# A selective-scan kernel on 8 cores: B spread by an fp32 matmul, C by DMA, silu from the table, and matmuls of zeros

## The chip, the cores and the metric

The kernel runs on the 8 cores of one Trainium2 chip, each with its own TensorE (PE), VectorE (DVE), ScalarE (ACT), GpSimd (POOL) and a queue SP that issues DMAs. Cores 0 to 3 are one die, 4 to 7 the other. There are four images and two cores to an image; both compute the whole scan and each gives half of the image out, one of them on the turned image. The metric is the device time of the slowest core in microseconds.

## The reference

What is computed, cut to what matters (x is 4 x 96 x 64 x 64 in fp32; patches of 8 x 8 pixels are independent sequences of L = 64; DN = 192 channels, N = 16 states, K = 4 directions, DT_R = 6):

```
h = layernorm(silu(instance_norm(x))) in 8 x 8 patches
xc, z = split(h @ in_proj_w)
xc = silu(conv3x3_depthwise(xc) + conv_b)
xs = [xc, xc transposed, and both reversed]                  # K = 4
dts, Bs, Cs = split(x_proj_w[k] @ xs[k])                      # 6 + 16 + 16 rows
delta = softplus(dt_w[k] @ dts + dt_b[k]);  A = -exp(A_logs)
for l in range(L):                                            # for each state n
    h = h * exp(delta_l * A) + (delta_l * u_l) * B_l
    y_l = sum over n of h * C_l
y = layernorm(sum of the four y, put back, + D * xs) * silu(z) @ out_proj_w
out = x + alpha * (silu(...) + y)
```

Behind it come a sparse 25 x 25 convolution on four channels and two layers of linear attention and a quantised feed-forward ("the token part").

## The kernel before, in words

`space_block` computes the scan part. An image is 8 chunks of 8 rows, 512 pixels (T = 512, eight patches) each. The 192 channels by 16 states of a direction are laid on 128 partitions as 8 pairs of states (NPAIRS = 8) by 3 tiles of 64 channels: a partition holds one channel and one of two states. A chunk is therefore 4 x 8 = 32 steps (NS), one for a direction and a pair, and each step covers 128 x 3 x 512 elements. A loop of 8 x 32 = 256 steps is run by every engine on its own, `main(c, s)`, with semaphores between them. In step s:

- TensorE spreads row C of the pair over the partitions, into `c_bank` (L394), by a bf16 matmul with the selector `sel_b`. So that nothing of fp32 is lost, the 128 projected rows lie in `rows` as the sum of three bf16 parts. It folds the two states and all pairs into `y_a` and `y_b` (`add`, L425; fp32, three steps behind, LAG = 3, and for the third tile two steps together on odd steps). Then `choose_b` (L411) spreads row B of step s+1 into `b_bank`, once VectorE has done its drive of step s. All of this is in order.
- ScalarE computes `decay` = exp(delta * A) of step s+1 in three activations (L579; two places, RING = 2, so it may begin when scan s-1 is done), and copies `c_bank` to one of three places of `c_all` (L586).
- VectorE multiplies delta * u (in `dd`) with B into `drive` (L748, PSUM; two instructions) and scans (L761; two instructions, 1024 and 512 elements).
- GpSimd multiplies the scanned states with C (L852, 1536 elements), which is what `add` waits for.

Work that comes once a chunk is put between steps by `STEPS_OF`, written out by hand: for each engine the step behind whose main work a part is done. `chunk_of` says for which chunk: parts "prep" and the first two "dt" are for the next chunk (mean and variance for the one after), "post" for the one before. Parts of "prep" are mean and variance of the layer norm, the convolution with the input projection folded in (CONV_A, CONV_B, nine taps in three parts, L466), ranks (RANK) and rows of B and C (PROJ), and the two gates. They share the PSUM bank `work`: `take_bank` lets TensorE wait until the reader before has read it. A silu (L600 to L605) is a copy, exp(-x), ln(1 + .), exp(-.) on ScalarE, all from one table, and a product on GpSimd (for the convolutions two products, by rows and turned by columns, L877 and L884). PROJ is split into `parts` by ScalarE (L625, L628), VectorE (`rest`, kept in `yln`, L780) and GpSimd (L890), and copied to `rows` by 12 DMAs of 32 KB a chunk (L328). Six "dt" units a chunk make delta and delta * u (six activations from L649, four products on GpSimd) in `stage`, from where SP copies each by four DMAs of 256 KB to `dd` (L342). "post" takes `y` out (JOIN), norms it (L509 to L515, L786, L792), gates it and projects it out (L522 to L525, L797). START is the same work for chunk 0 ahead of the loop.

SP issues all DMAs, in an order of its own written after the waits they need. `token_block`, about a tenth of the time, begins when the scan part has ended and isn't changed.

## Time and profile before

| | |
|---|---|
| median of 3 runs | 1626.41 us (1626.22 to 1642.85) |
| the profiled execution | 1625.25 us, span of its slowest core 1623.5 us (cores 1615.9 to 1623.5) |
| busy, share of the span | VectorE 87%, GpSimd 78%, TensorE 75% (pipelined), ScalarE 62% |
| mean granted TensorE clock | 0.789 to 0.798 of 2.4 GHz on the eight cores |
| DMA | 65.72 MB, queue time 17.5% of 16 engines |
| matmuls / activations / GpSimd instructions | 3330 / 1703 / 573 |

The profile is of core 7, the slowest. Times in it are from the span's start. TensorE's clock has two levels in it, granted 0.50 (1.2 GHz) and 1.00 (2.4 GHz); a figure between them is the mean over a stretch. An fp32 matmul stands in it as two records. In brackets behind a row of the timeline is the idle time of that engine ahead of it and what ended it.

### The profile page before, as it was taken

The numbers are of one execution on the slowest core, as the hardware profiler recorded it, in microseconds if no ns is written. First come the engines' busy times: TensorE is split into PE (matmuls) and PEld (weight loads), VectorE is DVE, ScalarE is ACT, GpSimd is POOL, SyncE is SP. The second block draws the span as 40 slices with busy tenths as digits, with TensorE's granted clock in tenths as the row PEclk, the third lists the DMA queues.
The fourth block names the chain that finished last, engine by engine and source line by source line (L and its number), as shares of the span: only waits on it lengthen the run. The fifth ranks groups of instructions, "written<-read, shape, count | busy, mean of one in ns | idle before, by whom it ended". The sixth has DMA issues, their size and how long they took to land. (4 is left out here: it accounts for less than half of the span.)

```text
span 1623.5 us, 12406 instructions; the slowest of 8 cores (1615.9 to 1623.5 us)
## 1 busy us (share of the span) xinstructions
PE 1218.7 (75%) x3330; PEld 327.2 (20%) x3330; DVE 1416.4 (87%) x1266; ACT 1006.0 (62%) x1703; POOL 1267.0 (78%) x573
## 2 busy tenths in 40 slices
PE   4677778877877787877877788778877676662986
PEld 1122112211221121211221122112211111110432
DVE  2199999999999999999999999999999999934374
ACT  3476667666566757675766666667676665422583
POOL 3289998989799989988898888998989888631352
PEclk9678768886888678877987788877886876765997
DMA  5212121212112212121121212121212121002000
GB/s 143 57 36 52 31 55 34 52 26 59 35 33 48 46 28 52 26 59 39 29 49 31 67 27 52 32 55 34 52 26 59 34 41 38 1 5 56 1 1 20
DMA packets 28544, 65.72 MB, mean 40 GB/s; under 512 B 7701, under 2 KB 12153, under 8 KB 28346
## 3 DMA queue, kind: packets, MB, share of 16 engines
q1 hardware_dynamic: 28474, 64.93, 17.5%
q8 instruction: 27, 0.44, 0.1%
q14 instruction: 43, 0.35, 0.1%
HBM read 8.81 MB, written 2.55 MB: 7 GB/s over the span
## 5 line engine op out<-in xcount | busy, mean ns | idle before, releaser
L852 POOL TENSOR_TENSOR hs<-hs,c_all 128x1536 f32<-128x1536 f32 x256 | 882.7, 3448 | 160.3 <-DVE hs L761 142.3
L761 DVE TENSOR_TENSOR_SCAN hs<-decay,drive 128x1024 f32<-128x1024 f32 (+1 forms) x512 | 866.6, 1731 | 0.8 <-ACT decay L579 0.8
L579 ACT ACTIVATE decay<-dd,a_neg 128x504 f32<-128x504 f32 x768 | 491.9, 703 | 309.4 <-DVE hs L761 309.0
L748 DVE TENSOR_TENSOR drive<-dd,b_bank 128x1024 f32<-128x1024 f32 (+1 forms) x512 | 461.0, 944 | 16.5 <-PE b_bank L411 16.0
L425 PE MATMUL y_a<-hs,fold 128*64 128x512 f32 x1024 | 356.2, 782 | 4.3 <-POOL hs L852 3.9
L411 PE MATMUL b_bank<-rows,sel_b 96*128 96x512 bf16 x256 | 119.4, 467 | 233.7 <-DVE drive L748 231.2
L425 PE MATMUL y_b<-hs,fold 128*64 128x512 f32 x512 | 186.1, 816 | 0.0
L394 PE MATMUL c_bank<-rows,sel_b 96*128 96x512 bf16 x256 | 117.7, 460 | 68.3 <-ACT c_all L586 65.5
L586 ACT ACTIVATE c_all<-c_bank 128x512 f32<-128x512 f32 x256 | 147.6, 576 | 16.8 <-PE c_bank L394 16.6
L466 PE MATMUL work<-pad,w_tap 97*128 97x512 f32 x270 | 155.2, 722 | 2.9 <-POOL pad L861 2.9
L411 PEld LDWEIGHTS b_bank<-rows,sel_b 96*128 96x128 bf16 x256 | 25.3, 99 | 525.8 <-DVE drive L748 452.9
L425 PEld LDWEIGHTS y_a<-hs,fold 128*64 128x64 f32 x1024 | 58.8, 157 | 119.7 <-issue 106.5
L466 PEld LDWEIGHTS work<-pad,w_tap 97*128 97x128 f32 x270 | 62.1, 231 | 65.3 <-issue 64.1
L425 PEld LDWEIGHTS y_b<-hs,fold 128*64 128x64 f32 x512 | 48.2, 181 | 110.6 <-issue 108.6
L498 PE MATMUL work<-dts,w_dt 32*128 32x512 f32 (+1 forms) x96 | 68.2, 797 | 2.7 <-DVE yln L780 1.5
L394 PEld LDWEIGHTS c_bank<-rows,sel_b 96*128 96x128 bf16 x256 | 25.9, 101 | 213.9 <-ACT c_all L586 144.3
L649 ACT ACTIVATE ex<-work 128x512 f32<-128x512 f32 x48 | 28.4, 592 | 58.8 <-PE work L498 32.8
L898 POOL TENSOR_TENSOR low<-low,ex 128x512 f32<-128x512 f32 x46 | 58.3, 1268 | 1.0
L906 POOL TENSOR_TENSOR stage<-stage,xs 128x512 f32<-128x512 f32 x46 | 58.7, 1275 | 0.0
L903 POOL TENSOR_TENSOR stage<-stage,low 128x512 f32<-128x512 f32 x46 | 58.5, 1272 | 0.0
L900 POOL TENSOR_TENSOR stage<-lg,stage 128x512 f32<-128x512 f32 x46 | 58.4, 1270 | 0.0
L1369 POOL TENSOR_TENSOR xa<-xa,tok_rs 96x512 f32<-96x512 f32 x16 | 20.7, 1297 | 44.3 <-ACT tok_rs L1298 44.3
(182 smaller groups left out, 1121.5 us busy)
## 6 DMA issues: line engine op xcount, KB each, us to landing
dd<-stage SPq DMA_DIRECT2D x192, 256.0 KB, 4.4
rows<-parts SPq DMA_DIRECT2D x96, 32.0 KB, 1.9
image<-in_x SPq DMA_DIRECT2D x4, 384.0 KB, 7.4
act_scratch<-hs SPq DMA_DIRECT2D x1, 1536.0 KB, 7.9
hact<-act_scratch SPq DMA_DIRECT2D x8, 192.0 KB, 2.6
hprep<-act_scratch SPq DMA_DIRECT2D x7, 192.0 KB, 2.4
strips<-field_scratch SPq DMA_DIRECT2D x4, 286.0 KB, 5.3
tokens_out<-tok_out SPq DMA_DIRECT2D x4, 192.0 KB, 2.2
```

The lines of the kernel that those rows point to most:

```text
L394: pe.matmul(c_bank[:, :], sel_b[:, NPAIRS + n, :], rows[:, k, :], start=True, stop=True).then_inc(c_ready, 1)
L411: pe.matmul(b_bank[:, :], sel_b[:, n, :], rows[:, k, :], start=True, stop=True).then_inc(b_ready, 1)
L425: return pe.matmul(dst, fold[:, :], src, start=s < 1 + (t == TILES - 1), stop=t < TILES - 1 and s == NS - 1, skip_group_check=True)
L466: i = pe.matmul(bank[:, :], w_tap[:, t, m, :], pad[:, :, m // 3:m // 3 + PS, m % 3:m % 3 + PS], start=m == 0, stop=m == 8)
L498: pe.matmul(work[:, :], w_dt[ranks, v, :], dts[ranks, :], start=True, stop=True).then_inc(dt_full, 1)
L579: i = act.activation(dst[:, :, lo:hi], src[:, :, lo:hi], ACT.Exp, scale=a_neg[:, k, t, n:n + 1])
L586: act.activation(c_all[:, at(c, NS, s) % CRING, :], c_bank[:, :], ACT.Copy).then_inc(c_copied, 1)
L748: dve.tensor_tensor(drive[:, tiles, :], dd[:, place_no(c, k) % PLACES, tiles, 1, :], b_bank[:, :].rearrange("p (o t) -> p o t", o=1).broad ...
L761: dve.tensor_tensor_scan(dst, dec, drv, 0.0, ALU.mult, ALU.add).then_inc(scan_done, 1)
L852: pool.tensor_tensor(r, r, c_all[:, at(c, NS, s) % CRING, :].rearrange("p (o t) -> p o t", o=1).broadcast_to([128, TILES, T]), ALU.mult).t ...
L903: pool.tensor_tensor(tile[:, 0, :], tile[:, 0, :], low[:, n % 2, :], ALU.add).then_inc(dt_pool, 1)
L906: pool.tensor_tensor(tile[:, 1, :], tile[:, 0, :], xs[:, c % 2, 2 if kind else k % 2, :], ALU.mult).then_inc(dt_pool, 1)
```

## The change

C no longer goes through TensorE and ScalarE: PROJ is copied once as fp32 to `proj`, SP stores it to DRAM (`crow`), and in each step two DMAs of 128 KB read one row each, broadcast over 64 partitions, into one of four places of `c_all` (CRING = 4). B is spread by an fp32 matmul of 32 rows with a selector `sel`, straight from `proj`, so the split in three parts and its DMAs, and `rest` on VectorE, are gone. Silu is one function of ScalarE with a table load before and one after it, and it writes `xs` and `gate` itself, so GpSimd's six products are gone. The convolutions are in five parts of two, two, two, one and two taps, and are written to the bank `spare`, which was `c_bank`; parts are moved by a step or so. SP's work is now in `STEPS_OF` too, between the loads of C. In steps whose own work is short, by a count of passes made when the program is built (`fills`), TensorE multiplies zeros in bf16 (512 columns each) and adds them to `y_a`: by that table none to nine a step, 134 in a chunk. (In chunk 0 they begin at step 4.)

```diff
-CRING = 3
+CRING = 4
...
-TAPS_OF = ((0, 1, 2), (3, 4, 5), (6, 7, 8))
+TAPS_OF = ((0, 1), (2, 3), (4, 5), (6,), (7, 8))
...
-        ("dt", 2): (0,), ("prep", CONV_A): (1, 2, 3), ("post", JOIN): (3,), ("dt", 3): (5,), ("post", 0): (6,),
-        ("dt", 4): (8,), ("post", 1): (9,), ("prep", CONV_B): (11, 12, 13), ("dt", 5): (15,),
-        ("prep", RANK): (18,), ("prep", PROJ): (19,), ("dt", 0): (20,), ("dt", 1): (22,),
+        ("dt", 2): (0,), ("prep", CONV_A): (0, 1, 2, 3, 4), ("post", JOIN): (3,), ("dt", 3): (5,), ("post", 0): (6,),
+        ("dt", 4): (8,), ("post", 1): (9,), ("prep", CONV_B): (7, 8, 10, 11, 12), ("dt", 5): (14,),
+        ("prep", RANK): (17,), ("prep", PROJ): (18,), ("dt", 0): (20,), ("dt", 1): (22,),
         ("prep", GATE_A): (24,), ("prep", GATE_B): (25,), ("prep", MEAN): (26,), ("prep", VAR): (28,), ("post", 2): (30,),
     },
     "scalar": {
-        ("dt", 2): (0,), ("post", JOIN): (2, 3), ("prep", CONV_A): (4,), ("dt", 3): (5,), ("post", 0): (7,),
-        ("dt", 4): (8,), ("post", 1): (10, 11), ("prep", CONV_B): (14,), ("dt", 5): (15,),
-        ("prep", RANK): (18,), ("prep", PROJ): (19, 20), ("dt", 0): (21,), ("dt", 1): (23,),
+        ("dt", 2): (0,), ("post", JOIN): (2, 3), ("prep", CONV_A): (5,), ("dt", 3): (5,), ("post", 0): (7,),
+        ("dt", 4): (8,), ("post", 1): (10, 11), ("prep", CONV_B): (13,), ("dt", 5): (15,),
+        ("prep", RANK): (17,), ("prep", PROJ): (18,), ("dt", 0): (21,), ("dt", 1): (23,),
         ("prep", GATE_A): (24,), ("prep", GATE_B): (25,), ("prep", MEAN): (27,), ("prep", VAR): (29,),
     },
     "vector": {
-        ("dt", 0): (None,), ("dt", 1): (None,), ("post", 0): (6,), ("post", 1): (10,), ("prep", PROJ): (19,),
+        ("dt", 0): (None,), ("dt", 1): (None,), ("post", 0): (6,), ("post", 1): (10,),
         ("prep", MEAN): (26,), ("post", 2): (31,),
     },
     "gpsimd": {
-        ("dt", 2): (1, 1, 2, 3), ("prep", CONV_A): (5, 5), ("dt", 3): (6, 6, 7, 8), ("dt", 4): (9, 9, 10, 11),
-        ("post", 1): (12, 13), ("prep", CONV_B): (15, 15), ("dt", 5): (16, 16, 17, 18),
-        ("prep", PROJ): (21,), ("dt", 0): (22, 22, 23, 24), ("dt", 1): (24, 24, 25, 26), ("prep", GATE_A): (27,),
-        ("prep", GATE_B): (28,), ("prep", VAR): (30,),
+        ("dt", 2): (1, 1, 2, 3), ("dt", 3): (6, 6, 7, 8), ("dt", 4): (9, 9, 10, 11), ("post", 1): (12, 13),
+        ("dt", 5): (16, 16, 17, 18), ("dt", 0): (22, 22, 23, 24), ("dt", 1): (24, 24, 25, 26), ("prep", VAR): (30,),
+    },
+    "sync": {
+        ("late", 0): (3,), ("prep", MEAN): (4,), ("dt", 2): (7,), ("dt", 3): (12,), ("dt", 4): (15,), ("dt", 5): (22,),
+        ("prep", PROJ): (23,), ("dt", 0): (28,), ("dt", 1): (30,),
     },
 }
 PARTS = {engine: sorted(((step, what, n, part) for (what, n), steps in places.items() for part, step in enumerate(steps) if step is not None),
                         key=lambda place: place[0]) for engine, places in STEPS_OF.items()}
 
+
+
+OWN, KEEP, ROOM = 10.5, 19, 22
+PASSES = {("prep", RANK): 8, ("prep", PROJ): 8, ("post", 0): 8, ("post", 1): 8, ("post", 2): 12}
+
+
+def passes(what, n, part):
+    return 4 * len(TAPS_OF[part]) if what == "prep" and n in (CONV_A, CONV_B) else PASSES.get((what, n), 4)
+
+
+def fills():
+
+    left, out = 0, []
+    for s in range(NS):
+        work = left + OWN + sum(passes(what, n, part) for step, what, n, part in PARTS["tensor"] if step == s)
+        out.append(max(0, math.ceil(KEEP - work)))
+        left = max(0, work - ROOM)
+    return out
+
+
+FILL = fills()
...
-        sel_b = sb("sel_b", [96, N, 128], BF16)
+        sel = sb("sel", [128, NPAIRS, 128])
...
+        zeros = sb("zeros", [128, 2], BF16)
...
-        pre = sb("pre", [128, 2, T])
-        sig = sb("sig", [128, 2, T])
...
-        parts = sb("parts", [128, 3, T], BF16)
-        rows = sb("rows", [96, K, T], BF16)
+        proj = sb("proj", [128, 2, T])
...
-        c_bank = ps("c_bank", [128, T])
+        spare = ps("spare", [128, T])
...
-            return c_bank if c == 0 and n in (CONV_B, RANK) else work
+            return spare if n == CONV_B or (n == CONV_A if c else n == RANK) else work
...
-            def copy_rows(c, directions):
-
-                sp.wait_ge(prep_pool, at(c, PP, POOL_LOW))
-                sp.sem_inc(unit_seen, 1)
-                for k in directions:
-                    if c:
-                        sp.wait_ge(c_ready, at(c - 1, NS, NPAIRS * (k + 1)))
-                    for part in range(3):
-                        sp.dma_start(rows[32 * part:32 * part + 32, k, :],
-                                     parts[32 * k:32 * k + 32, part, :]).then_inc(rows_copied[k], 16)
+            def store_c(c):
+
+                sp.wait_ge(prep_act, at(c, PA, ACT_PROJ))
+                if c >= 2:
+                    sp.wait_ge(weighted, at(c - 2, NS, NS))
+                sp.dma_start(d["crow"][c % 2], proj[:, c % 2, :]).then_inc(crow_out, 16)
+
+            def load_c(c, s):
+
+                k, n = STEPS[s]
+                slot, turn = at(c, NS, s) % CRING, at(c, NS, s) // CRING
+                if turn:
+                    sp.wait_ge(weighted, at(c, NS, s - CRING + 1))
+                if s == 0:
+                    sp.wait_ge(crow_out, 16 * (c + 1))
+                for half in range(2):
+                    row = 32 * k + N + half * NPAIRS + n
+                    sp.dma_start(c_all[half * DB:(half + 1) * DB, slot, :],
+                                 d["crow"][c % 2, row:row + 1, :].broadcast_to([DB, T])).then_inc(c_loaded[slot], 16)
...
+            def main(c, s):
+                if s is not None:
+                    load_c(c, s)
+
+            def work_part(what, c, n, part):
+                if what == "late":
+                    store(c)
+                    load_post(c + 1)
+                elif what == "dt":
+                    copy_unit(c, n)
+                elif n == MEAN:
+                    load_prep(c)
+                else:
+                    store_c(c)
+
+            run("sync", main, work_part, start=[("prep", 1, MEAN), ("prep", 0, PROJ), ("dt", 0, 0), ("dt", 0, 1)])
+            if chunks > 1:
+                store(chunks - 2)
+                load_post(chunks - 1)
...
-                k, n = STEPS[s]
                 if not (c or s):
                     pe.wait_ge(setup_dve, 9)
                     choose_b(0, 0)
-                if s or c:
-                    pe.wait_ge(c_copied, at(c, NS, s))
-                pe.matmul(c_bank[:, :], sel_b[:, NPAIRS + n, :], rows[:, k, :], start=True, stop=True).then_inc(c_ready, 1)
+                if s > LAG or (c and s < LAG):
+                    fill(FILL[s - 1])
                 if s >= LAG:
                     add(c, s - LAG)
                 elif c:
@@ -402,13 +425,21 @@
                 elif c + 1 < chunks:
                     choose_b(c + 1, 0)
 
+            def fill(n):
+
+                nothing = zeros[:, 0:1]
+                for _ in range(n):
+                    pe.matmul(y_a[:, :], nothing.broadcast_to([128, 128]), nothing.broadcast_to([128, T]), start=False, stop=False,
+                              skip_group_check=True)
+
             def choose_b(c, s):
                 k, n = STEPS[s]
                 if s or c:
                     pe.wait_ge(driven, at(c, NS, s))
-                if n == 0:
-                    pe.wait_ge(rows_copied[k], at(c, ROWS, ROWS))
-                pe.matmul(b_bank[:, :], sel_b[:, n, :], rows[:, k, :], start=True, stop=True).then_inc(b_ready, 1)
+                if s == 0:
+                    pe.wait_ge(prep_act, at(c, PA, ACT_PROJ))
+                ranks = slice(32 * k, 32 * k + 32)
+                pe.matmul(b_bank[:, :], sel[ranks, n, :], proj[ranks, c % 2, :], start=True, stop=True).then_inc(b_ready, 1)
...
-                        take_bank(prep_act, at(c, PA, act_silu(t) - 2), bank=bank)
+                        take_bank(prep_act, at(c, PA, act_silu(t)), bank=bank)
...
-            def copy_c(c, s):
-                if s >= CRING or c:
-                    act.wait_ge(weighted, at(c, NS, s - CRING + 1))
-                act.wait_ge(c_ready, at(c, NS, s + 1))
-                act.activation(c_all[:, at(c, NS, s) % CRING, :], c_bank[:, :], ACT.Copy).then_inc(c_copied, 1)
-
             def silu(c, i):
 
                 t, m = i % 2, DB if i == 3 else DA
                 n = (CONV_A, CONV_B, GATE_A, GATE_B)[i]
                 bank = bank_of(c, n)
                 act.wait_ge(prep_full, at(c, USES, n + 1))
-                if i >= 2:
-                    act.wait_ge(prep_pool, at(c, PP, pool_conv(i - 2)))
-                elif i == 0 and c:
-                    act.wait_ge(prep_pool, at(c - 1, PP, POOL_GATES))
-                elif i == 1 and c >= 2:
-                    act.wait_ge(post_full, at(c - 2, 3, 2))
-                act.activation(pre[0:m, t, :], bank[0:m, :], ACT.Copy).then_inc(prep_act, 1)
-                act.activation(sig[0:m, t, :], bank[0:m, :], ACT.Exp, scale=-1.0).then_inc(prep_act, 1)
-                act.wait_ge(prep_act, at(c, PA, act_silu(i) - 2))
-                act.activation(sig[0:m, t, :], sig[0:m, t, :], ACT.Ln, bias=1.0).then_inc(prep_act, 1)
-                act.wait_ge(prep_act, at(c, PA, act_silu(i) - 1))
-                act.activation(sig[0:m, t, :], sig[0:m, t, :], ACT.Exp, scale=-1.0).then_inc(prep_act, 1)
+                if c >= 2:
+                    act.wait_ge(*((dt_pool, at(c - 2, NV * DT_POOL, NV * DT_POOL)) if i < 2 else
+                                  (post_pool, at(c - 2, GATED, GATED))))
+                act.preload_act_table_set("silu_and_others")
+                if i < 2:
+                    by_rows, by_cols = (slice(0, DB), slice(DB, 128)) if t else (slice(0, 128), slice(0, 128))
+                    act.activation(xs[by_rows, c % 2, 2 * t, :], bank[by_rows, :], ACT.Silu).then_inc(prep_act, 1)
+                    act.activation(xs[by_cols, c % 2, 1 + t, :].rearrange("p (w j i) -> p w i j", w=NP, j=PS),
+                                   bank[by_cols, :].rearrange("p (w i j) -> p w i j", w=NP, i=PS), ACT.Silu).then_inc(prep_act, 1)
+                else:
+                    act.activation(gate[0:m, c % 2, t, :], bank[0:m, :], ACT.Silu).then_inc(prep_act, 1)
+                act.preload_act_table_set("natural_log_exp_and_others")
...
-                elif n == PROJ and part == 0:
+                elif n == PROJ:
                     act.wait_ge(prep_full, at(c, USES, PROJ + 1))
-                    if c:
-                        for k in range(K):
-                            act.wait_ge(rows_copied[k], at(c - 1, ROWS, ROWS))
-                    act.activation(parts[:, 0, :], work[:, :], ACT.Copy).then_inc(prep_act, 1)
-                elif n == PROJ:
-                    act.wait_ge(prep_dve, at(c, PD, DVE_REST))
-                    act.activation(parts[:, 1, :], rest[:, :], ACT.Copy).then_inc(prep_act, 1)
+                    if c >= 2:
+                        act.wait_ge(b_ready, at(c - 2, NS, NS))
+                        act.wait_ge(crow_out, 16 * (c - 1))
+                    act.activation(proj[:, c % 2, :], work[:, :], ACT.Copy).then_inc(prep_act, 1)
...
-                    dve.tensor_tensor(rest[:, :], work[:, :], parts[:, 0, :], ALU.subtract).then_inc(prep_dve, 1)
...
-                pool.wait_ge(c_copied, at(c, NS, s + 1))
+                pool.wait_ge(c_loaded[at(c, NS, s) % CRING], 32 * (at(c, NS, s) // CRING + 1))
...
-                    pool.tensor_tensor(gate[0:m, c % 2, t, :], pre[0:m, t, :], sig[0:m, t, :], ALU.mult).then_inc(prep_pool, 1)
...
-                        pool.tensor_tensor(xs[by_rows, c % 2, 2 * t, :], pre[by_rows, t, :], sig[by_rows, t, :],
-                                           ALU.mult).then_inc(prep_pool, 1)
...
-                        pool.tensor_tensor(xs[by_cols, c % 2, 1 + t, :].rearrange("p (w j i) -> p w i j", w=NP, j=PS),
-                                           grid(pre[by_cols, t, :]), grid(sig[by_cols, t, :]), ALU.mult).then_inc(prep_pool, 1)
...
-                    pool.tensor_tensor(parts[:, 2, :], rest[:, :], parts[:, 1, :], ALU.subtract).then_inc(prep_pool, 1)
```

Not shown are the semaphore counts that follow from it, buffers that are separate now (`ysq`), waits that name the new producers (`prep_act` for `prep_pool`), and the selector's layout.

## Rows read from the trace of the kernel before

**Rows 1.** Windows: us, busy us of each engine (instructions), granted clock, DMA share, GB/s.

```profile
592.80:763.30 170.50, 135.60 (x365) 34.57 (x364) 165.27 (x136) 113.88 (x196) 151.58 (x67) 0.79 0.19 42
```

**Rows 2.** Groups of VectorE by line: count, busy us, mean ns, idle before.

```profile
L761 DVE TENSOR_TENSOR_SCAN hs<-decay,drive 128x1024 f32<-128x1024 f32 (+1 forms) x512 | 866.6, 1731 | 0.8 <-ACT decay L579 0.8
...
L780 DVE TENSOR_TENSOR yln<-work,parts 128x512 f32<-128x512 f32 x8 | 5.3, 666 | 38.2 <-PE work L489 38.2
```

**Rows 3.** Timeline, VectorE: start, us, instruction; the loop's ends and one step.

```profile
81.30 1.83 DVE L748 TENSOR_TENSOR drive<-dd,b_bank 128x1024 f32<-128x1024 f32 x2 [3.36 <-PE b_bank L411]
...
1405.74 1.80 DVE L748 TENSOR_TENSOR drive<-dd,b_bank 128x1024 f32<-128x1024 f32 x2
...
1410.75 1.80 DVE L748 TENSOR_TENSOR drive<-dd,b_bank 128x1024 f32<-128x1024 f32 x2
...
1430.82 0.72 DVE L797 SCALAR_TENSOR_TENSOR image<-work,alpha,image 96x512 f32<-96x512 f32 x1
```

**Rows 4.** Waits of VectorE: us in total, times, longest.

```profile
DVE y L786 <- PE work L510: 19.3, 7, 12.5
DVE hprep L766 <- PE work L453: 16.9, 8, 3.4
DVE drive L748 <- PE b_bank L411: 16.0, 8, 3.4
```

**Rows 5.** Timeline around one wait for B, chunk 4.

```profile
762.31 0.61 PE L411 MATMUL b_bank<-rows,sel_b 96*128 96x512 bf16 x1 [1.13 <-DVE drive L748]
...
762.71 5.32 PE L466 MATMUL work<-pad,w_tap 97*128 97x512 f32 x6
...
770.15 1.92 PE L425 MATMUL y_b<-hs,fold 128*64 128x512 f32 x4
...
772.54 1.83 DVE L748 TENSOR_TENSOR drive<-dd,b_bank 128x1024 f32<-128x1024 f32 x2 [1.97 <-PE b_bank L411]
```

**Rows 6.** Timeline, TensorE at the full level: nine fp32 matmuls, one bf16.

```profile
40.04 7.92 PE L466 MATMUL c_bank<-pad,w_tap 97*128 97x512 f32 x18
...
1407.60 0.39 PE L411 MATMUL b_bank<-rows,sel_b 96*128 96x512 bf16 x1 [1.71 <-DVE drive L748]
```

**Rows 7.** DMA: timeline of SP's issues; issues by kind, KB each, us to landing.

```profile
782.51 3.25 SPq L342 DMA_DIRECT2D dd<-stage  x4
...
dd<-stage SPq DMA_DIRECT2D x192, 256.0 KB, 4.4
...
hprep<-act_scratch SPq DMA_DIRECT2D x7, 192.0 KB, 2.4
```

**Rows 8.** Timeline, GpSimd in the second step of rows 3.

```profile
1410.91 3.44 POOL L852 TENSOR_TENSOR hs<-hs,c_all 128x1536 f32<-128x1536 f32 x1 [1.57 <-DVE hs L761]
```

**Rows 9.** Timeline, TensorE: an fp32 matmul of 32 rows at either level.

```profile
83.72 2.07 PE L498 MATMUL work<-dts,w_dt 32*128 32x512 f32 x2
...
784.99 1.12 PE L498 MATMUL work<-dts,w_dt 32*128 32x512 f32 x2
```

**Rows 10.** Windows, columns as in rows 1: behind convolutions, behind quiet steps.

```profile
772.97:778.30 5.33, 5.33 (x16) 1.91 (x15) 5.33 (x5) 2.80 (x5) 3.74 (x3) 1.00 0.00 0
...
815.61:820.94 5.33, 2.51 (x4) 1.37 (x5) 5.33 (x6) 3.40 (x6) 5.32 (x3) 0.60 0.05 15
```

**Rows 11.** Timeline, ScalarE: eight silus, a table load, the next activation.

```profile
16.16 5.75 ACT L546 ACTIVATE hs<-image,shift,scale 96x512 f32<-96x512 f32 x8
...
21.93 1.28 ACT L549 ACT_TABLE_LOAD   x1
...
23.22 0.28 ACT L551 ACTIVATE a_neg<-a_neg 128x96 f32<-128x96 f32 x1
```

**Rows 12.** Timeline, ScalarE: the first activation of a unit, and the decay behind it.

```profile
787.65 0.58 ACT L649 ACTIVATE ex<-work 128x512 f32<-128x512 f32 x1
...
790.98 1.91 ACT L579 ACTIVATE decay<-dd,a_neg 128x504 f32<-128x504 f32 x3
```

**Rows 13.** Timeline, TensorE behind the loop: the last folds into `y_a`.

```profile
1434.45 1.97 PE L425 MATMUL y_a<-hs,fold 128*64 128x512 f32 x4 [3.90 <-POOL hs L852]
```

119 lines of the change are left out of this document (31 added, 88 removed).

## The prediction

> **What bounds the kernel now.** I read the windows first, one chunk long. In a chunk of 170.5 us VectorE is busy 165.27 us [rows 1], every chunk but the last alike. The groups by line say with what: the scans above all, behind the drive products, 32 times a chunk, and once a chunk the subtraction into `yln` that the change removes [rows 2]. The timeline gives the length of a step without a wait, 5.01 us from one drive to the next, and the ends of the loop: first drive at 81.30, last chunk's sum behind the last scan at 1430.82 [rows 3]. So the loop lasts 1349.5 us, 256 steps take 256 x 5.017 = 1284.4 of them, and the other 65 us are vector work that comes once a chunk, and waiting.
>
> The list of waits names the waiting. Taken off are those outside the loop: the longest of each row (3.4, 3.4 and 12.5 us, at the start and in the tail) and 1.1 more of `hprep` at 19 us. Inside are 12.4 us for `hprep` behind the mean matmul, 12.6 for the drive behind `b_bank` and 6.8 for `y` behind the second mean [rows 4], and 0.8 behind the first decay [rows 2]. Together **32.6 us, all but 0.8 of it TensorE being late**, not TensorE being full. Rows 5 show one such place: two thirds of a convolution cost TensorE 5.32 us of three matmuls at the low clock, the C matmul and the folds queue behind it, the folds of `y_b` start at 770.15, and B can only follow; VectorE waits 1.97 us. Elsewhere TensorE's own wait is that for ScalarE to empty `c_bank`, which it must do in order before folds and B.
>
> **Units.** An fp32 matmul of 512 columns is two records. Nine of them back to back took 7.92 us at the full level [rows 6]: 0.88 each. I call a quarter of that, 0.22 us, a pass; it is also what separates the bf16 B at the full level, 0.39 [rows 6], from that at the low one, 0.61 [rows 5]. At the low level (granted 0.50, 1.2 GHz) a pass is 0.44: three matmuls in 5.32 us [rows 5].
>
> **The change, part by part.**
>
> *C by DMA.* It removes a bf16 matmul (1 pass) and the copy out of `c_bank` per step, with the wait of TensorE for the copy. Neither is on VectorE, so this is worth only what TensorE's lateness was. Added are two DMAs of 128 KB a step on SP. Issue: four copies of a unit took 3.25 us [rows 7], 0.81 each, so 1.6 us a step and 4.9 in a step with a unit's copies, below 5.02. Landing: 192 KB from DRAM take 2.4 us, 256 KB 4.4 [rows 7]; bounds 2 and 5 us, I take 2.5, DRAM being the nearer row. Load s may start when GpSimd has weighted s-4, about 3.6 us into step s-3, and is wanted 16.5 us later at 0.15 us into step s+1, GpSimd starting 0.16 after the drive of that step and lasting 3.44 [rows 8]. Issue and landing take 4, with a unit's copies ahead 8. Cost nothing. If the cover went, every us over 12 would delay GpSimd, and after it the folds and B, all queued in order.
>
> *B by fp32 matmul.* It costs 4 passes in place of 1 and drops the three-way split with its DMAs. The nearest row, a 32-row fp32 matmul, took 1.12 us at the full level and 2.07 at the low one [rows 9]. B starts 0.15 us after both drives are done, 1.95 into a step, and is wanted at 5.02: margin 1.95 us at full, 1.0 at low, if TensorE is free then. Cost nothing at full; at low up to 1 us where work stands before it. The removed `rest` saves VectorE 0.67 us a chunk, seven times inside the loop: **4.7 us**.
>
> *Passes.* TensorE's own work rises from 8 passes a step to 10 (B 4, folds 4 and on odd steps 8). Parts of a chunk add 162, zeros 134, the skips 8: 624 passes x 0.22 = 137 us of a chunk of 165. The fullest steps have 22 to 24 passes, 5.3 us, 0.3 over, carried by B's margin; the zeros are not added there. The old packed steps had 12 + 8, but with waits for ScalarE between.
>
> *What becomes of the waits.* The mean for `hprep` (step 26) now finds the bank read early: ScalarE's gate needs a table load and one activation (1.28 and 0.72, below) from 3.95 us into step 25 (B, gate and 0.24 to land behind 1.95), so the bank is free at 0.9 into step 26; B ends at 2.85, the mean at 3.95. It is in time by 1 us, wait 2.1 to 0. The second mean (step 6) has two matmuls after B: 1.95 + 0.88 + 1.76 + 0.24 = 4.83 against 5.02; wait 1.1 to between 0 and 0.1. The `b_bank` waits of 1.9 stood behind three-tap parts at the low level; two taps and no C leave about 0.
>
> *Zeros.* The clock: in 772.97 to 778.30, full of convolution, 1.00 was granted, in 815.61 to 820.94, after quiet steps, 0.60 with TensorE busy 2.51 of 5.33 us [rows 10]. Every step now streams at least 18.5 passes, 4.1 of 5.02 us, nearly what the convolution steps streamed (20 passes), and the zeros lie in steps that had none. I take 0.95 or more for chunks 0 to 6. The price of a zero at full is none (it ends before the fold it precedes is wanted).
>
> *Silu from the table.* GpSimd loses six products a chunk, ScalarE 16 activations, and gets six and eight table loads. A load took 1.28 us and the next activation began 0.01 us after it; the eight silus before it ended at 21.91, 0.02 ahead of it [rows 11]. A silu with turned access is 5.75 / 8 = 0.72. The tightest place is step 5: decays 1.92, load 1.28, two silus 1.4, load 1.28, six activations of `dt` 3.33 [rows 12], decays 1.92: 11.2 us with 0.1 to start, against 5.02 x 2 + 1.80 = 11.84 when scan 7 wants its decay. Margin 0.5, cost nothing; above, each us that a pair of loads takes beyond the row is lost at this place.
>
> The Trainium skill, ScalarE: Activation LUTs, What ACT_TABLE_LOAD costs, puts about 1380 ns of drain beside each load, 2.66 us in all. By that, an estimate, step 5 would be 2.3 us late and the gates of steps 24 and 25 another 2.9, 5.2 a chunk, and nearly the whole gain would be gone (a rival below). The trace does not agree: no drain stands on either side of its load.
>
> *Start and end.* The rank matmuls no longer wait for GpSimd's products and the split falls away, but B(0) stands behind gates that now have a load in front and takes 2 us at the low level: first drive between 78 and 82, against 81.3 [rows 3]; I take 81. The first steps, at the low level with 24 passes in the first, cost 1.5 us in waits. In the last chunk no next chunk fills the steps, and the zeros don't make up for it until step 13: one cold step of 19 passes, 8.4 us, a wait of 3. The tail's first folds, 1.97 us a pair [rows 13], come at the full level: 1.5 us saved.
>
> **Sum**, against the profiled execution: 1625.25 (span 1623.5 and 1.75 around it) - 32.6 - 4.7 + 1.5 + 3 + 8 x 0.3 of small waits - 0.3 at the start - 1.5 at the end = 1593.05, say **1593**. The median of the runs is 1.2 above the profiled one, too little to move it. Floor: no wait at all, and a tail wholly at the full level (5 us): 1625.25 - 37.3 - 0.3 - 5 = 1583. Own range of this case 1583 to 1603.
>
> **Rivals.**
>
> *Half the waits stay* (0.10): places with 0.1 to 0.5 us of margin fail, 2 us a chunk. For: steps 5, 6 and 0 are that tight. 1593 + 16 = 1609.
>
> *Zeros at the low level* (0.08), the slower side. If the clock still falls inside a chunk, a step of 19 passes lasts 8.4 us and B is 3.3 late, where a quiet step of 8 passes (3.5 us) lost nothing before. The loop's gain is 4.7 us a chunk, so it decides from one and a half such falls a chunk; with three, 1593 + 8 x 10 = 1673. For: today the level changes many times a chunk. Against: a full step heals it, and 1.00 holds through the stretches that are streamed like this.
>
> *TensorE becomes the bound* (0.06): 624 passes fill the chunk of 164.7 us when a pass lasts 0.264. At 0.27 it is 168.5, 3.8 more a chunk: 1593 + 30 = 1623. Against: eighteen records at the end of 18 us of dense matmuls, on all cores alike, still took 0.44 each [rows 6]. The Trainium skill, TensorE: Matmul & The Clock Gate, The HAM clock gate, has a peak-current limit that takes a die to 13/16 of its clock when three cores run dense matmuls, though not on zeros; that would be the 0.27. The trace at 40 to 48 us does not show it, and is short.
>
> *ScalarE late* (0.04). If a switch costs twice its row, 2.56, step 5 is 2.56 - 0.5 = 2.1 late, and of the gates, which lie in two steps running, the second leaves the decay of step 27 2.6 late: 4.7 a chunk, 1593 + 7 x 4.7 = 1626. Against: [rows 11]. The skill's drain, above, is this case by a rule.
>
> *C late* (0.03), loads over 12 us: each us over is paid in up to 256 steps: from 1 us on, over 1650. Against: [rows 7].
>
> **Numbers.** The forecast has 0.69. 1% is 16 us, about what can be told from no change: below 1610 is faster. Faster: 0.69 and most of the first rival, 0.78. Same: the rest of it, TensorE as the bound, half of ScalarE late, and small forms of the others, 0.13. Slower 0.09. Range: own range, first rival, and toward TensorE as the bound: 1582 to 1618.
>
> **What would show it.** Right: drives 5.01 us apart nearly everywhere, VectorE's waits in the loop under 8 us, granted clock 0.95 or more in chunks 0 to 6, `hprep`, `y` and drive gone from the waits, first drive near 81, a load of 1.28 us with nothing beside it. Wrong: drive waiting for `b_bank` in many steps with a clock near 0.8; scans waiting for decay at step 7 or 27; GpSimd waiting for a DMA.

## The result, and the profile after the change

The changed kernel takes 1611.6 us (median of 1607.99, 1609.94, 1613.28 and 1705.2) against 1626.45 for the kernel before: ratio 0.9903, 95% interval 0.9885 to 0.992. It is faster by 1%, 15 to 17 us, where 32 were forecast. The profiled execution took 1607.99, span 1605.9. In some executions, as in the one of 1705.2, the cores of one die run at a lower clock; all ratios, here and below, leave those out, so that a ratio can lie below that of the plain medians, and differences of a few us are taken from ratios.

The loop went from 1349.5 us [rows 3] to 1413.02 - 79.70 = 1333.3, which is 16.2 us less. The start is 1.6 shorter than in rows 3 (first drive 79.70 against 81.30), and what follows the loop is as long as before, 192.9 against 192.7. So the loop tells the whole story. The list of waits, VectorE, after: the line waited for, then total us, times, longest.

```profile
DVE drive L769 <- PE b_bank L442: 23.2, 17, 4.9
...
DVE y L795 <- PE work L541: 15.5, 2, 12.5
...
DVE hprep L787 <- PE work L484: 6.3, 2, 5.2
```

Without the longest of each row and the other 1.1 of `hprep`, which lie outside the loop as in rows 4, the drive waits 18.3 us and `y` 3.0 inside: **21.3 us where 6.9 were forecast**. Before it was 32.6. The difference, 11.3, and the removed subtraction, 4.7, make 16.0 of the loop's 16.2. The timeline of VectorE, after, shows where the 21.3 lie (start, us; in brackets the wait ahead):

```profile
79.70 1.83 DVE L769 TENSOR_TENSOR drive<-dd,b_bank 128x1024 f32<-128x1024 f32 x2 [4.94 <-PE b_bank L442]
...
102.82 1.83 DVE L769 TENSOR_TENSOR drive<-dd,b_bank 128x1024 f32<-128x1024 f32 x2 [2.48 <-PE b_bank L442]
110.22 1.83 DVE L769 TENSOR_TENSOR drive<-dd,b_bank 128x1024 f32<-128x1024 f32 x2 [2.27 <-PE b_bank L442]
...
296.31 1.83 DVE L769 TENSOR_TENSOR drive<-dd,b_bank 128x1024 f32<-128x1024 f32 x2 [1.24 <-PE b_bank L442]
302.20 1.83 DVE L769 TENSOR_TENSOR drive<-dd,b_bank 128x1024 f32<-128x1024 f32 x2 [0.76 <-PE b_bank L442]
...
1270.66 1.83 DVE L769 TENSOR_TENSOR drive<-dd,b_bank 128x1024 f32<-128x1024 f32 x2 [1.89 <-PE b_bank L442]
1283.82 0.69 DVE L795 TENSOR_TENSOR y<-y,work 128x512 f32<-128x512 f32 x1 [3.00 <-PE work L541]
...
1413.02 0.72 DVE L806 SCALAR_TENSOR_TENSOR image<-work,alpha,image 96x512 f32<-96x512 f32 x1
```

Chunk 0 has five waits, 7.1 us in all, 5.1 of it in steps 3 to 5; the last chunk, from 1243.6 on, has three, 6.0; the six chunks between them nine, 8.2. The last of these nine, 1.16 us at 1237.91, is in the last step of the seventh chunk. All but one are waits for B, and each sits where TensorE ran at the low level or within some 9 us behind such a stretch. The windows of a chunk's length, columns as in rows 1 (after TensorE's, weight loads', VectorE's, ScalarE's and GpSimd's busy time comes the granted clock):

```profile
79.70:248.00 168.30, 151.08 (x447) 43.78 (x457) 161.21 (x129) 99.32 (x153) 137.34 (x57) 0.89 0.45 90
248.00:416.00 168.00, 157.96 (x502) 45.87 (x509) 165.97 (x136) 104.90 (x163) 144.72 (x61) 0.96 0.38 92
...
1088.00:1256.00 168.00, 152.18 (x486) 43.32 (x495) 165.80 (x136) 103.51 (x161) 143.61 (x59) 0.96 0.40 92
1256.00:1400.00 144.00, 122.79 (x345) 32.74 (x350) 137.96 (x113) 66.54 (x108) 114.46 (x46) 0.83 0.31 79
```

The middle chunks reach the 0.95 forecast. A mean of 0.96 hides falls to the low level, though, and VectorE pays for those, not for the mean: each middle chunk has one or two waits behind them. Chunk 0 is the odd place. Here is TensorE's timeline there:

```profile
83.66 3.78 PE L497 MATMUL spare<-pad,w_tap 97*128 97x512 f32 x4
87.38 2.07 PE L442 MATMUL b_bank<-proj,sel 32*128 32x512 f32 x2
89.38 3.78 PE L497 MATMUL spare<-pad,w_tap 97*128 97x512 f32 x4
93.09 2.07 PE L442 MATMUL b_bank<-proj,sel 32*128 32x512 f32 x2
```

And two windows of TensorE alone (length, busy us, granted clock, DMA share, GB/s):

```profile
91.70:94.70 3.00, 3.00 (x4) 0.50 0.41 81
...
100.70:103.70 3.00, 3.00 (x5) 0.50 0.29 72
```

TensorE streams with hardly a gap from 82.7 on and still gets 0.50 up to about 108. By the prediction's reasoning, passes streamed, it should have risen early in this stretch. Two kinds of matmul alternate here up to 98.8, where the folds join them, and one of the two is new: the B that reads 32 rows.

In the seventh chunk's last step the zeros themselves are in the way. The level falls, nine of them take 4 us and not 2, and B comes late, the drive waiting 1.16 us; the wait of 1.15 at 1357.81 has the same nine ahead of it. TensorE's timeline:

```profile
1230.08 4.02 PE L432 MATMUL y_a<-zeros 128*128 128x512 bf16 x9
...
1236.75 1.12 PE L442 MATMUL b_bank<-proj,sel 32*128 32x512 f32 x2
```

What went as forecast: the loads of ScalarE's table took the 1.28 us of rows 11, with nothing beside them and no scan waited for a decay. GpSimd waits in the loop only for the scan, never for a DMA, although a load of C landed in 3.5 us, not the 2.5 taken. The groups by line (busy us, mean ns, idle before):

```profile
L629 ACT ACT_TABLE_LOAD x32 | 41.1, 1283 | 0.6
...
L861 POOL TENSOR_TENSOR hs<-hs,c_all 128x1536 f32<-128x1536 f32 x256 | 883.2, 3450 | 205.6 <-DVE hs L782 205.6
```

The DMA issues by kind (KB each, us to landing):

```profile
c_all<-crow_scratch SPq DMA_DIRECT2D x512, 128.0 KB, 3.5
```

### The profile page after: what moved, and what is told of

It reads as the page before. It is cut to its first block and busy times, and to the rows that moved or that the text cites. A ratio compares the mean times of both kernels' runs of the same rounds, so it can differ in the third digit from the quotient of the medians.

```text
span 1605.9 us, 14193 instructions; the slowest of 8 cores (1600.4 to 1605.9 us)
## 1 busy us (share of the span) xinstructions
PE 1391.0 (87%) x4316; PEld 415.4 (26%) x4386; DVE 1411.5 (88%) x1258; ACT 923.1 (57%) x1423; POOL 1198.7 (75%) x518
## 5 line engine op out<-in xcount | busy, mean ns | idle before, releaser
L442 PE MATMUL b_bank<-proj,sel 32*128 32x512 f32 x512 | 301.8, 670 | 99.9 <-DVE drive L769 99.3
L456 PE MATMUL y_a<-hs,fold 128*64 128x512 f32 x1024 | 292.7, 652 | 10.6 <-issue 6.0
L432 PE MATMUL y_a<-zeros 128*128 128x512 bf16 x986 | 267.8, 405 | 5.7 <-issue 4.6
L442 PEld LDWEIGHTS b_bank<-proj,sel 32*128 32x128 f32 x512 | 77.9, 190 | 326.2 <-DVE drive L769 268.9
L432 PEld LDWEIGHTS y_a<-zeros 128*128 128x128 bf16 x1056 | 98.8, 103 | 243.1 <-issue 167.6
L497 PE MATMUL spare<-pad,w_tap 97*128 97x512 f32 x270 | 153.2, 692 | 0.0
L456 PE MATMUL y_b<-hs,fold 128*64 128x512 f32 x512 | 137.9, 618 | 0.0
L497 PEld LDWEIGHTS spare<-pad,w_tap 97*128 97x128 f32 x270 | 49.6, 205 | 94.4 <-issue 94.4
L456 PEld LDWEIGHTS y_b<-hs,fold 128*64 128x64 f32 x512 | 38.9, 146 | 82.9 <-issue 81.2
L529 PE MATMUL work<-dts,w_dt 32*128 32x512 f32 (+1 forms) x96 | 56.1, 665 | 1.9 <-ACT stage L671 1.2
L621 ACT ACT_TABLE_LOAD x32 | 41.1, 1283 | 19.5 <-PE work L497 12.4
```

The costliest lines, as they stand in the source:

```text
L432: pe.matmul(y_a[:, :], nothing.broadcast_to([128, 128]), nothing.broadcast_to([128, T]), start=False, stop=False, skip_group_check=True)
L442: pe.matmul(b_bank[:, :], sel[ranks, n, :], proj[ranks, c % 2, :], start=True, stop=True).then_inc(b_ready, 1)
L456: return pe.matmul(dst, fold[:, :], src, start=s < 1 + (t == TILES - 1), stop=t < TILES - 1 and s == NS - 1, skip_group_check=True)
L497: i = pe.matmul(bank[:, :], w_tap[:, t, m, :], pad[:, :, m // 3:m // 3 + PS, m % 3:m % 3 + PS], start=m == 0, stop=m == 8)
```

## The experiments

Ratios are to the kernel before in runs on the same chip; where only a ratio is given with a time, the time is the ratio's. "Wide B" means that B's matmul reads all 128 rows of `proj` and not 32.

**Are the zeros worth anything, and are more worth more?**

```
e1:  FILL = [0] * NS
e2:  OWN, KEEP, ROOM = 10.5, 22, 22        # was 19
```

> The changed kernel without its matmuls of zeros. Theory A: the waits of VectorE that are left (21.3 us in the loop of the changed kernel) are TensorE at the low clock level, and the zeros only shorten those stretches. Then without them the granted clock falls from 0.92 to about 0.80, the steps with two fp32 taps and a B of four passes come late at the low level, and the kernel is slower than the changed one by 10 to 30 us. Theory B: the waits are the price of B's four passes at any level; then the zeros give nothing and the time is within 4 us of the changed kernel's. Theory C: the zeros themselves are in the way of B; then it is faster by 5 us or more.

> The changed kernel with up to three more zeros in every step that has room: the count that each step is filled to is 22 instead of 19, about 90 zeros more a chunk. Theory A: the clock falls inside chunks behind steps of 19 passes; with 22 it holds at 1.00 in chunks 1 to 6, their 7 us of waits shrink to 1 or 2, and the kernel gains about 5 us. Theory C (zeros in the way): a step of 22 passes is 4.8 us of 5.02, with no room for any delay; slower by 5 us or more.

Without zeros: 1651.2 us, ratio 1.0167 [1.0146, 1.0187]. So the zeros are worth about 40 us beside the narrow B, and without them the rest of the change makes the kernel 25 us slower. More of them give it all back: 1625.1, ratio 0.9999 [0.9971, 1.0027]. The waits for B without zeros:

```profile
DVE drive L769 <- PE b_bank L442: 46.2, 35, 4.9
```

And with more of them, on core 7 and on core 0 of the profiled execution:

```profile
DVE drive L769 <- PE b_bank L442: 39.0, 42, 4.9
...
DVE drive L769 <- PE b_bank L442: 21.3, 28, 4.9
```

A window of this second kernel in the same execution, on core 0 and on core 7, columns as above:

```profile
584.00:720.00 136.00, 133.86 (x459) 41.20 (x467) 133.34 (x110) 82.88 (x131) 114.70 (x49) 0.99 0.37 86
...
584.00:720.00 136.00, 135.26 (x391) 38.17 (x390) 112.41 (x93) 71.58 (x112) 97.71 (x40) 0.80 0.30 77
```

TensorE's timeline in that window:

```profile
601.69 1.34 PE L442 MATMUL b_bank<-proj,sel 32*128 32x512 f32 x2
```

At 22 passes TensorE has hardly any idle time left even at full (133.86 of 136.00 us on core 0), so any lateness stays, and VectorE stands idle for 2.7 us of this window. And there is a clock between the two levels: 0.80 for some 150 us on cores 6 and 7, with B at 1.34 us where full gives 1.12 and low 2.07 [rows 9]; in the window it costs VectorE 23.6 us. So most of core 7's 39.0 us belong to that stretch, and core 0 shows what 22 passes cost without it. The Trainium skill, TensorE: Matmul & The Clock Gate, section The HAM clock gate, has a peak-current limit of 13/16 which takes a whole die and which all-zero operands do not trip; 13/16, or 0.81, is close to the 0.80, but here cores 4 and 5 of the same die stayed at 0.99. Nothing but extra zeros was added here, among real matmuls, and they filled the idle time between those.

**Are the first and last chunks short of zeros?** The zeros are counted chunk by chunk from the parts that the chunk really has: the table has 164 for the first, 142 for the seventh and 242 for the last, where the changed kernel's has 134 for each.

```
-FILL = fills()
+FILL = [fills(c) for c in range(CHUNKS)]     # a part counts only if 0 <= chunk_of(c, what, n) < CHUNKS
-                    fill(FILL[s - 1])
+                    fill(FILL[c][s - 1] if s else FILL[c - 1][NS - 1])
```

> The changed kernel with the zeros counted chunk by chunk from the work that is really there: 164 instead of 133 in the first chunk, 242 in the last, 142 in the one before it, the rest as they were. Theory A: the last chunk loses the clock four times because the work of a next chunk is missing; with the zeros in its place its 7.2 us of waits fall to about 1: 6 us gained, the first chunk's waits of 7.1 us stay, as they stand ahead of its fifth step. Rival: zeros don't hold the clock as real work does; then the gain is under 2 us.

1604.8 us, ratio 0.9864 [0.9848, 0.9881]: about 6 us less than the changed kernel, of the 7.2 that its last chunk and the step ahead of it wait. In the profiled execution none of these four waits is left. The window of the last chunk had 0.83; now:

```profile
1256.00:1400.00 144.00, 135.25 (x464) 40.58 (x461) 143.98 (x117) 68.79 (x111) 119.21 (x47) 0.96 0.29 79
```

**Is it the 32 rows of B?** The matmul's duration does not depend on the rows, so only the clock can. B is chosen from all four directions' rows and summed, so its values are others, at the same number of passes:

```
-                ranks = slice(32 * k, 32 * k + 32)
-                pe.matmul(b_bank[:, :], sel[ranks, n, :], proj[ranks, c % 2, :], ...)
+                pe.matmul(b_bank[:, :], sel[:, n, :], proj[:, c % 2, :], ...)
```

> The changed kernel with B's matmul over all 128 rows of proj instead of the 32 of its direction (so B is the sum over four directions, and the output is not the reference's): as many passes, as many columns. If only the length of the stream matters to TensorE's clock, nothing changes: within 2 us of the changed kernel. If a matmul of 32 rows does less to keep the clock up, the low level at the start (28 us long in the changed kernel, with TensorE streaming without a gap) becomes short, the granted clock rises from 0.92 toward 0.95, and 5 to 15 us are gained.

**1592.9 us**, ratio 0.9794 [0.9779, 0.9809]. One edit of the operand's rows gives 18 us (0.9903 to 0.9794), and the time forecast. The waits for B, from the list:

```profile
DVE drive L768 <- PE b_bank L441: 7.1, 5, 4.6
```

TensorE's timeline at the place shown above:

```profile
85.42 3.78 PE L496 MATMUL spare<-pad,w_tap 97*128 97x512 f32 x4
88.99 1.91 PE L441 MATMUL b_bank<-proj,sel 128*128 128x512 f32 x2
90.70 2.46 PE L496 MATMUL spare<-pad,w_tap 97*128 97x512 f32 x4
92.99 1.02 PE L441 MATMUL b_bank<-proj,sel 128*128 128x512 f32 x2
```

A window of TensorE alone there, and one of a chunk with all engines:

```profile
91.70:94.70 3.00, 3.00 (x8) 0.98 0.07 10
...
248.00:416.00 168.00, 156.37 (x512) 48.40 (x512) 167.89 (x137) 108.05 (x168) 146.13 (x60) 1.00 0.45 92
```

The same instructions in the same order reach the full level at about 91 us where the kernel with the narrow B stayed low until 108. The wide B had no head start: at 81.6 the narrow one ran side by side with the 32-row matmul of `dt`, the wide one ahead of it, and the convolution began at 85.42 here, at 83.66 there. Inside the loop the drive waits 7.1 - 4.6 = 2.5 us. The loop is 1313.1 us (79.53 to 1392.60).

**The same with B's own values, and in halves of 64 columns.** A wide selector for the true B needs 16 KB a partition, more than was free. Two matmuls with one selecting column each do it, broadcast over 64 columns:

```
+                for half in range(2):
+                    i = pe.matmul(b_bank[half * DB:(half + 1) * DB, :], sel[:, s, half:half + 1].broadcast_to([128, DB]),
+                                  proj[:, c % 2, :], ...)
```

> B for the directions's own rows over all 128 rows of proj, as two matmuls of 64 columns each (one selecting column for each half of b_bank), otherwise the changed kernel. Theory (a matmul over 128 rows holds the clock, one over 32 rows does not; a pair of 64-column matmuls runs side by side like a pair of folds): B takes about 1.1 us at the full level, granted clock 0.95 or more, time 1590 to 1597, as with the wide B. Rival 1 (64 columns hold it no better than 32 rows): granted clock 0.92, 1608 to 1616. Rival 2 (the pair runs one after the other, 8 passes in place of 4: 752 passes x 0.22 = 165 us a chunk of 165): TensorE is the bound, drive waits in most steps, over 1620.

Ratio 0.9795 [0.9773, 0.9816], 1590.8 to 1599.1 in three runs, the same as the wide B. The pair costs what one B did. B has its own values here, and this version beats both kernels, the one before by 2.05%. It also met the middle clock, on cores 0 and 1 of the profiled execution, for 150 us. TensorE's timeline on core 2, at full:

```profile
502.96 1.03 PE L442 MATMUL b_bank<-proj,sel 128*64 128x512 f32 x4
```

A window of core 1:

```profile
432.00:582.00 150.00, 148.47 (x480) 41.23 (x478) 139.91 (x114) 89.27 (x137) 121.11 (x51) 0.81 0.41 92
```

That stretch cost VectorE 10 us of waiting on these cores (139.91 busy of 150), and the execution 8 us against the best.

**What are zeros worth beside the wide B, and do zeros of 32 rows serve?**

```
e6, e11:  FILL = [0] * NS                      # e6 on the wide B, e11 on the halves
e7:       FILL counted by chunk, as in e3, on the wide B
e8:       nothing = zeros[0:32, 0:1]           # on the wide B; [32, 128] by [32, T]
```

> The wide B (all four directions' rows summed, so B's values are other ones) and no zeros at all. Zeros were worth 40 us beside the narrow B (1651 against 1611). Theory A (the narrow B was most of what let the clock fall, and with the wide one the steps' own work holds it): 1593 to 1603. Theory B (quiet steps of 10 to 12 passes let the clock fall whatever rows B uses): granted clock 0.80 to 0.88, 1615 to 1640. Between them both count.

> The wide B (values as above) with the zeros counted chunk by chunk from the work that the chunk really has. With the narrow B the counting gave 6.8 us. Theory (the waits of the first and last chunks stand for what the wide B left: clock 0.93 and 0.92 there): 2 to 6 us less than the wide B's 1593, so 1587 to 1591, last chunk's granted clock 0.97 or more. Rival (the cold start of the first chunk is all that is left): 1592 to 1594.

> The wide B (values as above), but the zeros taken over 32 rows in place of 128; as long in passes. Theory (what counts is rows at work, whether in B or in the zeros): the clock falls in the quiet steps, granted 0.88 to 0.94 in the middle chunks, 1600 to 1620, and VectorE waits for the drive there. Rival 1 (only B's rows matter, zeros of any rows do): 1591 to 1595. Rival 2 (32-row zeros are worth nothing): equal to the wide B without zeros.

> B in two column halves over all 128 rows (B's values as in the changed kernel), and no zeros at all. With the wide B the zeros were worth 4 us (1597 against 1593). Theory (the halves hold the clock as the wide B does): 1594 to 1600, granted clock 0.86 to 0.90, against 1651 for the narrow B without zeros. Rival (halves of 64 columns count half, and with zeros the difference was hidden): 1605 to 1630.

Without any zeros the wide B gives ratio 0.9822 [0.9802, 0.9841], about 1597 us, and the halves 0.9837 [0.9794, 0.988]. Zeros are worth 4 to 7 us here, not 40. Counting them by chunk adds nothing: 1595.5, ratio 0.981 [0.9796, 0.9825]; this expectation missed, as the wide B's last chunk already had 0.96. And zeros over 32 rows do harm: ratio 0.9932 [0.9913, 0.9952], some 18 us slower than no zeros at all. The waits for B of the wide B without zeros, and a window over its loop:

```profile
DVE drive L768 <- PE b_bank L441: 11.0, 6, 4.6
```

```profile
79.70:1400.00 1320.30, 1047.55 (x2803) 279.16 (x2802) 1311.35 (x1065) 797.62 (x1238) 1128.88 (x461) 0.90 0.37 91
```

The waits for B with zeros of 32 rows, and TensorE's timeline around a fall:

```profile
DVE drive L768 <- PE b_bank L441: 32.8, 22, 4.6
```

```profile
616.59 0.39 PE L432 MATMUL y_a<-zeros 32*128 32x512 bf16 x1
...
619.84 1.12 PE L441 MATMUL b_bank<-proj,sel 128*128 128x512 f32 x2 [1.85 <-DVE drive L768]
620.80 3.51 PE L496 MATMUL spare<-pad,w_tap 97*128 97x512 f32 x4
```

The mean clock misleads here: over the whole span it is 0.88 on the core without zeros, with 11.0 us of waits, and 0.92 on the one with narrow zeros, with 32.8. At the low level a quiet step without filling still ends in time, and one that carries filling does not.

**Does C by DMA cost anything, and do the smaller parts of the convolution bring anything?** In e9 C is loaded in the first four steps only, and GpSimd weighs with old rows afterwards. In e12 the convolutions have three parts of three taps again. Both on the wide B.

```
e9:   if turn: return                          # in load_c
e12:  TAPS_OF = ((0, 1, 2), (3, 4, 5), (6, 7, 8))
      ("prep", CONV_A): (1, 2, 3)   ("prep", CONV_B): (10, 11, 12)
```

> The wide B, and C loaded from DRAM only in the first four steps, after that never again (GpSimd weighs with old rows): the two 128 KB loads of each later step are gone, and SP's waits for GpSimd with them. Theory (C by DMA costs nothing, as forecast): 1591 to 1595, as the wide B with its loads. Rival (the loads press on the copies of the units or on the chip's DRAM, HBM reading 76 MB with them): 3 to 10 us less, 1583 to 1590, and the first drive or the starts of a direction earlier.

> The wide B with zeros, each convolution again in three parts of three taps (tensor steps 1 to 3 and 10 to 12), in the changed kernel's banks. Theory (parts that fit a step are needed: three taps are 12 passes beside 10 to 12 of the step's own, 22 to 26 against 23 that a step holds): 0.3 to 0.7 us lost in each of six steps a chunk, 2 to 4 us a chunk at most, 1600 to 1620. Rival (at the full level B's margin of 1.9 us carries a full step and a lighter one behind it makes up): 1592 to 1596.

Without the loads: 1593.8, 1593.9 and 1605.7 us (ratio 0.9832 [0.978, 0.9884]), against 1592.9 with them; in the 1605.7 cores 4 to 7 had a granted clock of 0.93 to 0.94, the others 0.95 to 0.96. The 67 MB of the loads (512 x 128 KB) cost nothing that shows. With three parts: 1591 us, ratio 0.9778 [0.9761, 0.9796], no slower than five parts; the rival of that expectation held. Steps of 22 to 26 passes are carried by B's margin. That half of the change brings nothing once the clock is up; its waits for B are the shortest seen, all but 0.5 us at the start:

```profile
DVE drive L768 <- PE b_bank L441: 5.1, 2, 4.6
```

**Would zeros alone have done it?** The kernel before with the zeros and nothing else, 200 a chunk (its own work is 8.5 passes a step):

```
+OWN, KEEP, ROOM = 8.5, 19, 22      # and fills(), fill() as in the change, on the kernel before
+                    fill(FILL[s - 1])          # ahead of the folds, behind C
```

> The kernel before with zeros alone: each step filled to the same 19 passes, its own work counted as 8.5; its B and C stay bf16 matmuls over 96 rows, its convolution in three parts. Theory (the waits of before were mostly those of the low level, which 96 to 128 rows and zeros lift): granted clock 0.90 or more, VectorE's waits for the drive and y go from 20 us to under 6, time 1605 to 1613, so that half of the gain was to be had by zeros alone. Rival 1 (the waits of before are those for the emptied c_bank and for the banks, whatever the clock): 1620 to 1630. Rival 2 (zeros stand in the way of B behind c_bank's wait): over 1630.

1622.5 us, ratio 0.9964 [0.9951, 0.9978]: about 6 us, less than half of what was expected, and the time of its first rival. The clock rose to 0.95 to 0.98 in the six chunks between the first and the last, but 28 us of waits stayed in the loop (the list over 81:1426 us; 3.4 of the drive's are the start). Those waits:

```profile
DVE drive L781 <- PE b_bank L444: 19.1, 8, 3.4
DVE yln L813 <- PE work L522: 6.4, 4, 1.6
DVE hprep L799 <- PE work L486: 4.9, 6, 0.8
...
DVE y L819 <- PE work L543: 0.5, 1, 0.5
```

The sum is nearly the old one, but these are not the old waits. The seven of the drive in the loop of the kernel before lay in steps 3, 13 and 27 (12.6 us), and none of them is left: at the full level a convolution's part of three taps takes 2.8 us and not 5.3 [rows 5]. Those for `y` went from 6.8 to 0.5, those for `hprep` from 12.4 to 4.9. In all, 26 of the 31.8 us of waiting for TensorE are gone. In their place are seven waits of the drive in step 26 (15.7 us) and four of the subtraction into `yln` in step 19 (6.4), where the kernel before had none. Here is such a place in both kernels. TensorE before, in its chunk 2, where no drive waits:

```profile
548.18 0.61 PE L394 MATMUL c_bank<-rows,sel_b 96*128 96x512 bf16 x1 [3.49 <-ACT c_all L586]
...
550.62 0.61 PE L411 MATMUL b_bank<-rows,sel_b 96*128 96x512 bf16 x1
```

With the zeros, TensorE and then VectorE:

```profile
550.85 0.61 PE L418 MATMUL c_bank<-rows,sel_b 96*128 96x512 bf16 x1 [3.40 <-ACT c_all L619]
551.26 2.84 PE L435 MATMUL y_a<-zeros 128*128 128x512 bf16 x7
...
555.04 0.39 PE L444 MATMUL b_bank<-rows,sel_b 96*128 96x512 bf16 x1
...
555.47 1.83 DVE L781 TENSOR_TENSOR drive<-dd,b_bank 128x1024 f32<-128x1024 f32 x2 [1.42 <-PE b_bank L444]
```

Both stand about 3.4 us behind ScalarE's copy of C. Before, B follows 2.4 us later and is in time. Here the level has fallen in that idle stretch, seven zeros take 2.84 us between C and the folds that B follows, and the drive starts 1.42 us late. So the zeros did lift the clock and take away the waits of the low level, and gave most of it back by standing ahead of B. The change takes the wait for C out of TensorE's queue. Zeros at places where they delay no B were not tried on the kernel before.

## Why the prediction was right and wrong, step by step

**The step that failed is the one on the clock**: "Every step now streams at least 18.5 passes ... I take 0.95 or more for chunks 0 to 6." It counted a 32-row matmul as a full pass. In length it is one: 1.12 us at the full level for 32 rows [rows 9] and 1.12 or 1.13 for 128. For the clock it was not. With the same matmuls in the same places, 128 rows of B in place of 32 moved chunk 0's rise from about 108 us to 91, the middle chunk's clock from 0.96 to 1.00, and the time by 18 us, to 1592.9. The zeros show the same from the other side: over 128 rows they gain 4 us beside the wide B, over 32 rows they lose 18. The Trainium skill, TensorE: Matmul & The Clock Gate, section Why this matters for your kernels, has a single 32-row matmul as long as a 128-row one, and the trace agrees in the durations.

Three terms of the sum were mis-sized by it. The cold first steps cost 5.1 us, not 1.5; the last chunk 6.0, not 3; the small waits of all the other places 10.2, not 2.4. That is 14.4 us more, and the loop that the sum gives (1349.5 - 37.3 + 6.9 = 1319.1) lies 14.2 under the 1333.3 measured. Outside the loop the misses nearly cancel: the tail's 1.5 us did not come (192.9 against 192.7), the start gave 1.6 and not 0.3. In the last chunk and the step ahead of it the count of zeros was short as well, and with the narrow B that alone was worth about 6 us.

**Right in mechanism, and tested.** C by DMA at no cost: the loads left out gave nothing, and the landing was 3.5 us where 2.5 was taken, far inside the 12 that were there. The wait for `hprep` in the loop went, and that for the second mean except once (3.0 at 1283.82, in the last chunk at the low level). The subtraction's 4.7 us came: the waits alone explain 11.3 of 16.2. The table loads at 1.28 us with nothing beside them: behind the silus ScalarE stood idle for 0.6 us in all ahead of 32 loads. The Trainium skill, ScalarE: Activation LUTs, What ACT_TABLE_LOAD costs, has a drain of about 1380 ns with each load; the trace agrees on the load and shows no drain. ScalarE was late nowhere. With the clock repaired the loop has 2.5 us of waits for B where the sum had 6.9, so that term was even too high. That the wide B then takes just the 1593 forecast is in part luck: its loop is 6.0 us shorter than the sum's (1313.1 against 1319.1), and what follows the loop is longer (195.6 us, where 191.2 were forecast).

**Right on the waits, wrong on the parts.** The argument made the waits of before ones of the low level. With the clock up in the kernel before, 26 of 31.8 us of them went, and those that came in their place were of the zeros' own making. The two-tap parts, though, were given a hand in removing the `b_bank` waits, and three taps in the changed kernel's banks do as well beside the wide B. "The price of a zero at full is none" held at full; at the low level seven or nine zeros ahead of B cost 1.2 to 2.9 us.

**The rivals.** The time came out near the one for "half the waits stay", 1609, but not by its mechanism: the places that failed were not the steps of 0.1 to 0.5 us of margin but those where the clock was low. "Zeros at the low level" had the right worry, a fall inside a chunk with steps that are now full, and the wrong price: the nine middle waits cost 0.5 to 1.2 us each, where 3.3 were put. It acted as it says at 1237.91 and 1357.81, and in step 26 of the kernel before with zeros (1.4 to 2.9 us each). On the whole zeros over 128 rows still gained time in every kernel that was filled to 19 passes. "TensorE becomes the bound" is what 22 passes a step did in e2, and its 0.27 us pass exists: in the stretches at 0.80 a 32-row B of four passes took 1.34 us, 0.33 a pass as the record counts it against 0.28 at full (the prediction's own unit was 0.22 at full). It came in some executions and not others, and not in the profiled one of the changed kernel.

What stays open: how the gain over the kernel before divides among C off TensorE, the convolution's own bank and the dropped split, as each was not undone by itself; whether what counts is the number of rows or which strips of them are used, and where between 32 and 128 the line lies. The last two were not tried. Also open is what starts the stretches at 0.8, which were seen in kernels with and without the change of rows.

## What to carry to other kernels

When filling or moving work to hold TensorE's clock, look at how many rows each matmul reads, not only at how long it streams: a selector that can read all 128 rows, with zeros where nothing is wanted, costs the same time and was worth 18 us here, and filler over few rows was worse than none. Keep filler out of the way of what another engine waits for: at the low level it takes twice as long, and ahead of B it cost the kernel before most of what the clock gave. Do not judge the clock by its mean over a chunk; look for the falls, and ask whether the step behind each still ends in time. And try the parts one by one once the clock holds: only then did it show that the five-part convolution brought nothing, and that zeros, worth about 40 us beside a narrow B, were worth 4 beside a wide one.

## What the runs showed of the hardware that was not expected

- TensorE streaming with hardly a gap, 97-row matmuls and a 32-row B in turn and from 98.8 us on folds of 128 rows between them, stayed at a granted 0.50 (1.2 GHz) for some 25 us; with B over 128 rows it was at 0.98 (2.4 GHz) after about 9 us.
- A granted clock of 0.80 or 0.81 for about 150 us, on two cores of a die while the others ran at full, in e2 and e5, neither at 1.2 nor at 2.4 GHz, and cores 6 and 7 of e2 ended 16 us behind cores 4 and 5 (1641.6 and 1642.7 against 1625.9 and 1625.3).
- Two 32-row matmuls of different rows, B and one of `dt`, ran side by side: starts at 81.59 and 81.69 us, 1.21 and 1.19 long. With B over 128 rows they ran one after the other.
- Two 64-column matmuls into the two halves of a bank took 1.03 us together at the full level, as a pair of folds does.
- Row-wise broadcast loads of 128 KB from DRAM, 512 of them on one queue, landed after 3.5 us (median), and the copies of `dd` beside them went from 4.4 us [rows 7] to 5.0, at no cost in time.
